# Reordering TensorE and VectorE work inside an attention head, and splitting a layer-norm loop in two, in a fused attention and mixture-of-experts layer

## What was changed

Three things change; the arithmetic doesn't.

1. In a step, the order of the pieces. It was f0 to f3, softmax tail of the first half, f4, PT0, f5, PT1, f6, PT2, f7, tail of the second half, PT3, in odd steps the product with v for two heads (32 matmuls) and its output. It becomes f0 to f3, tail, PT0, PT1, f4, in even steps the product of one head (16 matmuls), f5, PT2, f6, PT3, f7, tail, in odd steps the product of the other head and the output.
2. The product with v is emitted one head at a time, in two steps, and each half signals its end.
3. In the layer norm before the experts, `t2n` and `xn_tm` get a second buffer, and the loop emits the normalisation of tile `tc` before the transposes and copies of tile `tc-1`.

```diff
-                            for f in range(5):
+                            for f in range(4):
                                 slots.append(emit_sfill(u, h, f))
-                                if f == 3:
-                                    emit_softmax_tail(u, h, 0, slots[0:4])
+                            emit_softmax_tail(u, h, 0, slots[0:4])
                             if pend_pt:
                                 emit_ptfill(u, i - 1, 0)
+                                emit_ptfill(u, i - 1, 1)
+                            slots.append(emit_sfill(u, h, 4))
+                            if avA:
+                                t_av_done = emit_avhalf(u, (i - 2) // 2, 0)
                             slots.append(emit_sfill(u, h, 5))
                             if pend_pt:
-                                emit_ptfill(u, i - 1, 1)
+                                emit_ptfill(u, i - 1, 2)
                             slots.append(emit_sfill(u, h, 6))
-                            if pend_pt:
-                                emit_ptfill(u, i - 1, 2)
-                            slots.append(emit_sfill(u, h, 7))
-                            emit_softmax_tail(u, h, 1, slots[4:8])
                             if pend_pt:
                                 emit_ptfill(u, i - 1, 3)
                                 g = i - 1
                                 pt_read_t[g % 2] = tS.n
                                 pts_done[g] = (bank_guard[0]["v"], bank_guard[1]["s"])
+                            slots.append(emit_sfill(u, h, 7))
+                            emit_softmax_tail(u, h, 1, slots[4:8])
...
+                            if i == 16:
+                                t_av_done = emit_avhalf(u, 7, 0)
-                        if i >= 3 and i % 2 == 1:
+                        if avB:
                             c = (i - 3) // 2
-                            t_av = emit_av(u, c)
+                            t_av = emit_avhalf(u, c, 1)
...
-            t2n = FD(nc.sbuf_tensor("t2n", [128, 1024], F32))
-            xn_tm = FD(nc.sbuf_tensor("xn_tm", [128, 1024], BF16))
+            t2n = [FD(nc.sbuf_tensor(f"t2n{i}", [128, 1024], F32)) for i in range(2)]
+            xn_tm = [FD(nc.sbuf_tensor(f"xn_tm{i}", [128, 1024], BF16)) for i in range(2)]
...
+            for tc in range(TC + 1):
+                if tc < TC:
+                    ln_chain(tc)
+                if tc >= 1:
+                    xn_transpose(tc - 1)
```

More of the change, by code:

```diff
@@ L414, in emit_ptfill, with emit_avhalf @@
                         bank_guard[bank]["s"] = sS.n
[L416 to L433, removed]
+                def emit_avhalf(u, c, hh):
+                    h = 2 * c + hh
+                    WAIT("tensor", vS, pts_done[h][0])
+                    WAIT("tensor", sS, pts_done[h][1])
+                    if hh == 0:
+                        WAIT("tensor", vS, av_guard)
+                    for t2c in range(TC):
+                        OP("tensor", lambda t, t2c=t2c, hh=hh, h=h: t.matmul(
+                            av_ps[hh * 64:(hh + 1) * 64, :],
+                            vT[:, t2c * 1024 + h * 64: t2c * 1024 + (h + 1) * 64],
+                            PTs[h % 3][:, t2c * 256:(t2c + 1) * 256],
+                            start=(t2c == 0), stop=(t2c == TC - 1),
+                            tile_position=(0, hh * 64)),
+                           writes=[("avps", hh, hh + 1)],
+                           inc=(tS if t2c == TC - 1 else None))
                     return tS.n
@@ L473, in build_nc @@
                         pend_pt = (1 <= i <= 16)
+                        avA = (i >= 2 and i % 2 == 0 and (i - 2) // 2 < 8)
+                        avB = (i >= 3 and i % 2 == 1)
                         if i < 16:
@@ L579, in build_nc, with ln_chain @@
             s_xn_tc = [None] * TC
-            for tc in range(TC):
+            xn_guard = [None, None]
+            v_xn_tc = [None] * TC
+            def ln_chain(tc):
+                par = tc % 2
                 xc = xr[:, tc * 1024:(tc + 1) * 1024]
@@ L603, in build_nc @@
                 WAIT("vector", sS, s_rstd2)
[L604 to L610, removed]
+                OP("vector", lambda v, xc=xc, par=par: v.tensor_scalar(
+                    t2n[par][:, :], xc, lnt[:, 3:4], lnt[:, 2:3], ALU.add, ALU.mult),
+                   reads=[("lnt", 2, 4)], writes=[("t2n", par, par + 1)], inc=vS)
+                OP("vector", lambda v, par=par: v.bn_stats(stA[:, 0:6], t2n[par][:, 0:512]),
+                   reads=[("t2n", par, par + 1)], writes=[("stA", 0, 1)])
+                OP("vector", lambda v, par=par: v.bn_stats(stA[:, 6:12],
+                                                           t2n[par][:, 512:1024]),
                    writes=[("stA", 1, 2)])
@@ L629, in build_nc @@
                 WAIT("vector", sS, s_rstd3)
-                OP("vector", lambda v: v.tensor_scalar(
-                    t2n[:, :], t2n[:, :], lnt[:, 8:9], lnt[:, 7:8], ALU.add, ALU.mult),
-                   reads=[("lnt", 7, 9), ("t2n", 0, 1)], writes=[("t2n", 0, 1)])
+                OP("vector", lambda v, par=par: v.tensor_scalar(
+                    t2n[par][:, :], t2n[par][:, :], lnt[:, 8:9], lnt[:, 7:8],
+                    ALU.add, ALU.mult),
+                   reads=[("lnt", 7, 9), ("t2n", par, par + 1)],
+                   writes=[("t2n", par, par + 1)])
@@ L633, in build_nc @@
                 WAIT("vector", vS, v_gb)
-                OP("vector", lambda v: v.tensor_tensor(t2n[:, :], t2n[:, :], gbc[:, :],
-                                                       ALU.mult),
-                   reads=[("t2n", 0, 1)], writes=[("t2n", 0, 1)])
+                OP("vector", lambda v, par=par: v.tensor_tensor(
+                    t2n[par][:, :], t2n[par][:, :], gbc[:, :], ALU.mult),
+                   reads=[("t2n", par, par + 1)], writes=[("t2n", par, par + 1)])
                 OP("vector", lambda v: v.drain())
-                OP("vector", lambda v: v.tensor_tensor(xn_tm[:, :], t2n[:, :], bbc[:, :],
-                                                       ALU.add),
-                   reads=[("t2n", 0, 1)], writes=[("xn_tm", 0, 1)], inc=vS)
@@ L641, in build_nc, with xn_transpose @@
-                v_xn = vS.n
-                WAIT("tensor", vS, v_xn)
+                WAIT("vector", tS, xn_guard[par])
+                OP("vector", lambda v, par=par: v.tensor_tensor(
+                    xn_tm[par][:, :], t2n[par][:, :], bbc[:, :], ALU.add),
+                   reads=[("t2n", par, par + 1)], writes=[("xn_tm", par, par + 1)],
+                   inc=vS)
+                v_xn_tc[tc] = vS.n
+            def xn_transpose(tc):
+                nonlocal tp2_guard
+                par = tc % 2
+                WAIT("tensor", vS, v_xn_tc[tc])
@@ L643, in build_nc @@
                 WAIT("tensor", sS, tp2_guard)
                 for dc in range(DC):
-                    OP("tensor", lambda t, dc=dc: t.transpose(
+                    OP("tensor", lambda t, dc=dc, par=par: t.transpose(
                         tp_ps2[:, dc * 128:(dc + 1) * 128],
-                        xn_tm[:, dc * 128:(dc + 1) * 128], ident[:, :]),
+                        xn_tm[par][:, dc * 128:(dc + 1) * 128], ident[:, :]),
                        writes=[("tpps2", 0, 1)],
                        inc=(tS if dc == DC - 1 else None))
+                xn_guard[par] = tS.n
```

## The program it belongs to

```python
x = x + attn(layernorm(x), w_Q, w_K, w_V)       # softmax(q k^T / 8) v, 16 heads
x = x + ffn(layernorm(x))
# ffn: layer norm once more (gamma, beta), router, then
for e in range(8):
    out = out + comb[:, e:e+1] * (silu(clip(gate, -10, 10)) * up @ down_w[e])
out = out + shared_expert(xn)
```

## The kernel as it stood

| | |
|---|---|
| time before, median of 3 | 8260.77 us |
| profiled execution: its time / its span | 8263.21 us / 8261.6 us |
| TensorE busy | 6970.7 us (84%) |
| VectorE busy | 3631.9 us (44%) |
| ScalarE busy | 1663.3 us (20%) |
| stretch 1300 to 1600 us (attention) | TensorE 173.96 busy of 300, VectorE 157.11, ScalarE 133.04, granted clock 0.61 |
| stretch 3000 to 4000 us (experts) | TensorE 984.58 busy of 1000, granted clock 0.99 |

### Profiler output for the unedited kernel

The page is one execution under the profiler, slowest core; times in us unless marked ns, Lnnn a source line. Parts: engine busy times, 40 slices in busy tenths (PEclk is TensorE's granted clock), DMA queues, the critical chain, the costliest instruction groups (busy, mean ns, idle before and its releaser), DMA issues.

```text
span 8261.6 us, 95731 instructions; the slowest of 8 cores (8255.6 to 8261.6 us)
## 1 busy us (share of the span) xinstructions
PE 6970.7 (84%) x34052; PEld 3331.4 (40%) x34052; DVE 3631.9 (44%) x7269; ACT 1663.3 (20%) x3635; POOL 617.6 (7%) x814
## 2 busy tenths in 40 slices
PE   4756555555552999999999999999999999999999
PEld 2433333333331444444444444444444444444444
DVE  4455555555556444444444444444444444434433
ACT  0244444444432111011101111011111111011110
POOL 0000000000000111011100111011100111001110
PEclk9756666656655999999999999999999999999999
DMA  2100000000010333233332333233332334233332
GB/s 56 16 1 1 1 1 1 1 1 1 1 16 3 39 37 46 31 36 39 46 34 34 36 39 46 31 36 37 41 42 31 39 36 49 31 34 39 36 46 57
DMA packets 605785, 236.88 MB, mean 29 GB/s; under 512 B 555152, under 2 KB 567440, under 8 KB 605328
## 3 DMA queue, kind: packets, MB, share of 16 engines
q0 software_dynamic: 600720, 213.98, 23.1%
q1 hardware_dynamic: 4608, 16.78, 0.6%
HBM read 436.25 MB, written 8.39 MB: 54 GB/s over the span
## 4 chain that ended last, share of the span: by engine, by line
PE 76%; ACT 8%; DVE 8%; issue 4%; DVEq 3%; DMA 0%; ACTq 0%; SPq 0%; POOL 0%; POOLq 0%
PE dnps L843 23%; PE gups L793 22%; PE gups L799 22%; ACT Pt L345 7%; PE PT L386 3%; DVEq L46 3%; DVE nmax L321 2%; PE avps L426 2%; PE S L312 2%; PE pjps L233 1%; DVE PTs L401 1%; PE pjps L257 1%; DVE dens L355 0%; DVE dens L362 0%; DVE nmax L335 0%
## 5 line engine op out<-in xcount | busy, mean ns | idle before, releaser
L793 PE MATMUL gups<-xnF,gug 128*128 128x512 bf16 x8448 | 1997.4, 379 | 0.5 <-DVE a_sb L820 0.4
L799 PE MATMUL gups<-xnF,guu 128*128 128x512 bf16 x8448 | 1996.8, 379 | 0.0
L843 PE MATMUL dnps<-dn,a_sb 128*128 128x512 bf16 x8448 | 1867.4, 385 | 84.8 <-DVE a_sb L820 84.8
L814 ACT ACTIVATE gsl<-gcl 128x512 bf16<-128x512 bf16 x1056 | 664.6, 629 | 4872.8 <-DVE gcl L808 4872.8
L808 DVE TENSOR_SCALAR gcl<-gups 128x512 bf16<-128x512 f32 x1056 | 730.6, 692 | 1355.3 <-PE gups L799 1355.3
L843 PEld LDWEIGHTS dnps<-dn,a_sb 128*128 128x128 bf16 x8448 | 833.8, 99 | 1118.4 <-issue 151.7
L853 DVE SCALAR_TENSOR_TENSOR xr<-dnps,combs,xr 128x512 f32<-128x512 f32 x1024 | 769.0, 751 | 1078.5 <-PE dnps L843 1078.5
L793 PEld LDWEIGHTS gups<-xnF,gug 128*128 128x128 bf16 x8448 | 826.8, 98 | 998.2 <-issue 2.5
L799 PEld LDWEIGHTS gups<-xnF,guu 128*128 128x128 bf16 x8448 | 827.0, 98 | 997.9 <-issue 1.9
L820 DVE SCALAR_TENSOR_TENSOR a_sb<-gups,gsl 128x512 bf16<-128x512 f32 x1056 | 730.6, 692 | 877.7 <-ACT gsl L814 877.7
L312 PE MATMUL S<-kF,qF 64*128 64x512 bf16 x1024 | 509.8, 533 | 545.2 <-ACT Pt L345 523.3
(11 more groups left out here) (90 smaller groups left out, 1607.5 us busy)
## 6 DMA issues: line engine op xcount, KB each, us to landing
gug<-guw POOLq DMA_DIRECT2D x256, 256.0 KB, 4.6
guu<-guw POOLq DMA_DIRECT2D x256, 256.0 KB, 5.2
dn<-dnw POOLq DMA_DIRECT2D x256, 256.0 KB, 11.7
xr<-x SPq DMA_DIRECT2D x16, 512.0 KB, 16.0
out<-xr SPq DMA_DIRECT2D x16, 512.0 KB, 2.7
wslab<-w_k POOLq DMA_DIRECT2D x4, 512.0 KB, 15.1
wslab<-w_v POOLq DMA_DIRECT2D x4, 512.0 KB, 7.1
wslab<-w_q POOLq DMA_DIRECT2D x4, 512.0 KB, 7.0
```

The costliest lines, as they stand in the source:

```text
L793: OP("tensor", lambda t, sgl=sgl, gbuf=gbuf, kc=kc, tt=tt, th=th: t.matmul(gup_ps[sgl][:, :], gu_g[gbuf][:, kc * 128:(kc + 1) * 128], xnF[ ...
L799: OP("tensor", lambda t, sul=sul, gbuf=gbuf, kc=kc, tt=tt, th=th: t.matmul(gup_ps[sul][:, :], gu_u[gbuf][:, kc * 128:(kc + 1) * 128], xnF[ ...
L814: OP("scalar", lambda s, ebuf=ebuf: s.activation(gsl[ebuf][:, :], gcl[ebuf][:, :], AF.Silu), reads=[("gcl", ebuf, ebuf + 1)], writes=[("gs ...
L843: OP("tensor", lambda t, slot=slot, j=j, tc=tc, dh=dh, dbuf=dbuf: t.matmul(dn_ps[slot][:, :], a_sb[:, j * 2048 + tc * 128: j * 2048 + (tc ...
```

## Forecast, written ahead of the run

In attention no engine was taken to be full; a loop between VectorE and ScalarE set the step. The terms 84 - 35 - 12 - 15 = +22 us gave 8283 us, with a range of 8195 to 8350 us.

## Measured

Run time went up by 0.85%.

The ratio of the changed kernel's times to those of the kernel before is 1.0085, with a 95% interval of 1.0049 to 1.0121: slower, by less than 2%. The shortest run went from 8259.66 to 8301.55 us, 41.9 us more. In the two traces every core of the changed kernel (8286.0 to 8302.8 us) takes longer than every core of the kernel before (8255.6 to 8261.6 us).

The account below looks back on a forecast made before the run.

Parts of the forecast that it names:

- forecast of a small loss: Whole kernel: +22 us, to 8283 us; chance 0.94 of a time within 2%, 0.02 of slower by over 2%.
- VectorE and ScalarE set the pace, and TensorE matters only where a score tile comes late: Attention step: no engine is full; maxima, combination, exponentials and row sums loop between both engines; no size of its own.
- The chain of PT2, f6, PT3, f7 and a maximum makes 120 steps 0.7 us longer, +84 us: Attention, first maximum after the row sums to second combination: 4.72 us on TensorE against 4.04 us before; +84 us.
- less 15 us for steps with the higher clock: Same attention stretch: in some steps TensorE still runs at the higher clock, transposes taking 0.62 instead of 1.01 us; -15 us.
- The strong rival: Attention: denser TensorE work keeps the clock high in most steps, 0.35 us gained in each of 120, about 8172 us; no chance given.
- Half of the product with v moves into idle time, about -35 us: Attention: half the product fills idle TensorE time, so VectorE's 50.4 us wait for it mostly goes; about -35 us.
- The two small ScalarE operations of the layer norm no longer queue behind eight copies, -12 us: Layer norm before the experts: the 1.56 us wait falls to about half, 15 times 0.8 us; -12 us.

## Afterwards

### Why the forecast of a small loss was right, and where its sum was off

**The main cause.** The changed kernel is 41.9 us slower in the shortest runs (ratio 1.0085, 1.0049 to 1.0121) because on TensorE the last score tile of a step, f7, was put behind the last group of eight transposes, PT3. VectorE needs f7 for the last maximum of the step and after it has nothing else to do; the exponentials and all that follows hang on it. Taking this one piece back in the changed kernel brought 8225.92 us instead of 8301.55; doing this piece alone in the kernel before brought 8340.74 us instead of 8261.07. It costs 76 to 80 us net, nearly twice what the whole change costs. Done alone it makes the steps 95.4 us longer in all, and 16.3 us come back because the product with v starts earlier by it. In the changed kernel it makes them 75.4 us longer; there some 30 even steps take 8.0 us with this piece and without, at the higher clock. The rest of the change wins about 34 us back, 12 us of them by the new layer-norm loop. The ratio of either of these two kernels to the kernel before has 1 in its interval; it is the shortest runs and the traces of all 8 cores (attention 2090.8 to 2097.3 us with the piece taken back, 2192.4 to 2199.4 us with the piece alone, 2114.9 to 2120.4 us before) that tell them apart.

**VectorE and ScalarE set the pace, and TensorE matters only where a score tile comes late: right.** VectorE combines the maxima of four score tiles twice a step. From the second combination of an even step to the first of the next step nothing moved (435.1 and 435.5 us in all 64). Only the stretch with the late tile, from the first to the second combination of a step, became longer, by 73.8 us over all 128 steps.

**The chain of PT2, f6, PT3, f7 and a maximum makes 120 steps 0.7 us longer, +84 us, less 15 us for steps with the higher clock: the mechanism right, both sizes too small, and their sum close by luck.** The sum of the two terms is +69 us, the traces show +73.8 us. Taken apart they are about +110 and -36 us: with both halves of the product back in the odd steps, where no such step takes 8.0 us any more, the distances between the two combinations add up to 1157.8 us, against 1047.8 us in the kernel before and 1121.6 us in the changed one. Where the clock is low the distance between the two combinations of a step went from 8.23 to 9.14 us, 0.91 us and not 0.7: the chain had left out the hand-over from f7 to its maximum and the start of the copy behind the row sums. Against this, 27 even steps run at 8.0 us (on the other cores 25 to 41). Busy times and granted clock of two stretches of the changed kernel, one in such an even step and one in the odd step that follows (window: length, busy us of each engine and instructions, granted clock, DMA share, GB/s):

```profile
1503.10:1507.20 4.10, 2.10 (x20) 1.10 (x20) 3.46 (x9) 1.63 (x4) 0.00 (x0) 1.00 0.00 0
1519.00:1523.00 4.00, 2.97 (x18) 1.75 (x18) 3.25 (x6) 0.49 (x2) 0.00 (x0) 0.50 0.02 4
```

The clock is at its higher level (1.00, 2.4 GHz) in the first and at the lower one (0.50, 1.2 GHz) in the second, and the timeline of the first shows what that does to the same chain:

```profile
1505.24 0.61 PE L386 MATMUL PT<-ident,Pt 128*128 128x128 bf16 x8 [1.84 <-DVE PTs L401]
...
1505.78 0.39 PE L312 MATMUL S<-kF,qF 64*128 64x512 bf16 x1
...
1506.10 0.62 PE L386 MATMUL PT<-ident,Pt 128*128 128x128 bf16 x8
...
1506.65 0.39 PE L312 MATMUL S<-kF,qF 64*128 64x512 bf16 x2
1506.70 1.28 DVE L321 TENSOR_REDUCE nmax<-S 128x1 f32<-128x512 f32 x2
```

At that clock f7 is there in time, and the stretch is VectorE's own work, from 1504.30 to the combination at 1508.07, 3.77 us; the forecast had said about 3.7 for this case. What TensorE did ahead of the first stretch is 16 matmuls of the half product, without a pause (1500.63 to 1503.08 us, where the mean granted clock is 0.78); with the product whole in odd steps no even step runs at 8.0 us. The Trainium skill, page "TensorE: Matmul & The Clock Gate", section "What's actually happening", says that the clock knows only two levels and follows how busy the engine has been; the trace agrees, with 1.00 and 0.50 in these two stretches. The strong rival, that the clock would be high in most steps and the time about 8172 us, came true in 27 of about 120 steps only (41 on the core that had most).

**Half of the product with v moves into idle time, about -35 us: wrong in size and in cause.** This is the step that failed: the term is 14 us short, most of the 20 us between the predicted +22 us and the +41.9 us of the shortest runs. VectorE's wait for the product, 50.4 us between 500 and 2150 us, had been read as one thing. It was two: 24 short waits in odd steps, 15.1 us in all, and 6 long ones at the ends of blocks, 35.3 us, and the long ones are still there after (28.1 us in 6). All in all the term is -15.6 us behind odd steps and -5.6 us at seven block ends, and the latter is in part the choice of the core (over the 8 cores 133.5 to 137.1 us before and 126.9 to 133.5 us after). And the short waits did not go because the product was halved: with the whole product back in one piece in the changed kernel they stay away (482.2 us against 483.4 us), and with the kernel before changed only by PT3 ahead of f7 they go as well (499.0 to 482.7 us). In both the product starts 1.0 us ahead of VectorE's second combination, in the kernel before less than 0.1 us. When instead PT3 goes back behind f7 and the product stays halved, the waits are away too (482.2 us): it starts only 0.2 us ahead of the combination, but lasts 2.2 to 3.6 us and not 3.6 to 5.3. So either is enough; when PT3 was moved, there was nothing left for the halving to win. That the halving alone, without the early PT0 and PT1, would do was not run. What the halving brought instead is the higher clock in even steps (inner distances 1157.8 to 1121.6 us), less 11.8 us by which the block ends became longer.

**The two small ScalarE operations of the layer norm no longer queue behind eight copies, -12 us: right.** The stage takes 153.4 us instead of 165.4 us, and alone, in the kernel before, the new loop brought 11.5 us in the shortest runs. The wait fell from 1.56 to 0.66 us, by a little over half.

**What stays open.** Why only some of the even steps get the higher clock, 25 to 41 by core, was not looked into. That the block ends get shorter with the product whole was seen and not tested; in the one block end that I looked at (that of the fourth block), the granted clock in the middle 6 us is 1.00 with the product whole and 0.55 in the changed kernel, which fits.

### What to carry to other kernels

On an engine that works its list in order, sort by who waits: what the pacing engine needs next goes ahead of what is needed only in the next step. The transposes moved here had a whole step of time, the score tile behind them had none, and one group of 1.03 us ahead of it cost some 0.9 us in each of about 90 steps.

When a total of waits is to be credited to a change, split it by place first (here 24 short and 6 long ones), and ask of each piece of the change if it alone would remove them; two pieces that both do are not worth the sum. And split a forecast into its terms after the result too: here two terms were too small, by 26 and 21 us, with opposite signs, and the sum hid it.

### What the runs showed of the hardware that was not expected

- The same score tiles and transposes in the same order take 3.77 us between two VectorE instructions where the granted clock is 1.00, and 4.89 us where it is 0.50. Work put early into a step, not on any critical chain, changed the speed of the chain some microseconds later: with 16 matmuls moved into the even steps, the distances inside the steps fell by 36.2 us in all. By core the gain differs: the same sum is 1105.4 to 1123.6 us on the 8 cores of the changed kernel, while with the product whole it is 1156.6 to 1157.9 us.
- Piece by piece: a group of eight transposes takes 1.03 us at the clock of 0.50 and 0.62 us at 1.00, a score matmul 0.61 and 0.39 us.
